# Cross-attention on eight cores: the sums of two bias vectors made by GpSimd in place of TensorE

### What does this kernel compute?

```python
def layer_norm(x, gamma, beta):
    mu = jnp.mean(x, axis=-1, keepdims=True)
    var = jnp.mean(jnp.square(x - mu), axis=-1, keepdims=True)
    return (x - mu) * jax.lax.rsqrt(var + EPS) * gamma + beta

text_p = jnp.einsum('bld,dh->blh', H_l, W_text) + b_text      # (16, 512, 512)
audio_p = jnp.einsum('bsd,dh->bsh', H_a, W_audio) + b_audio   # (16, 512, 384) x (384, 512)
Q = layer_norm(text_p, g1, beta1)
K = layer_norm(audio_p, g2, beta2)
V = audio_p
scores = jnp.einsum('blh,bsh->bls', Q, K) / sqrt(512)
alpha = jax.nn.softmax(scores, axis=-1)
H_hyper = jnp.einsum('bls,bsh->blh', alpha, V)
H_hyper = jnp.einsum('blh,hk->blk', H_hyper, W_out) + b_out
return layer_norm(H_hyper + H_l, g_out, beta_out)
```

### What was edited?

The sum over the partitions is made by GpSimd's `partition_all_reduce` into a new SBUF tile `b_totals`, once `b_sums` is there. TensorE's product with ones is gone, and with it the splitting of batch 1's first chunk and TensorE's wait for the mean; all chunks run in plain order. VectorE reads `b_totals` in place of R[3], and does so behind the `lo` parts of all three audio chunks.

```diff
-        b_sums, b_mean = sb("b_sums", [P, 2]), sb("b_mean", [P, 2])
+        b_sums, b_totals, b_mean = sb("b_sums", [P, 2]), sb("b_totals", [P, 2]), sb("b_mean", [P, 2])
...
-            def project_audio(b, k, cs=range(KH), between=lambda n: None):
+            def project_audio(b, k):
...
-                    between(n)
-                    for c in cs:
+                    for c in range(KH):
...
-            def sum_biases():
-
-                pe.wait_ge(s_bsums, 2)
-                nc.tensor.matmul(R[3][:, 0:2], ones[:, :], b_sums[:, :], start=True, stop=True).then_inc(s_btotal, 1)
...
-            def biases_summed_first(n):
-                if n == 1:
-                    sum_biases()
-
-            project_audio(0, 0)
-            project_audio(1, 0, range(KH - 1), between=biases_summed_first)
-            pe.wait_ge(s_bmean, 1)
-            project_audio(1, 0, (KH - 1,))
-            project_audio(0, 1)
-            project_audio(1, 1)
-            project_audio(0, 2)
-            project_audio(1, 2)
+            for k in range(KD):
+                project_audio(0, k)
+                project_audio(1, k)
...
             first_audio_lo(0)
+            first_audio_lo(1)
+            first_audio_lo(2)
             dve.wait_ge(s_btotal, 1)
-            nc.vector.tensor_scalar(b_mean[:, :], R[3][:, 0:2], -1.0 / H, None, ALU.mult).then_inc(s_bmean, 1)
-            first_audio_lo(1)
+            nc.vector.tensor_scalar(b_mean[:, :], b_totals[:, :], -1.0 / H, None, ALU.mult).then_inc(s_bmean, 1)
             dve.wait_ge(s_bmean, 1)
             centre_biases()
-            first_audio_lo(2)
...
             pool.wait_ge(s_const, 2)
+            pool.wait_ge(s_bsums, 2)
+            nc.gpsimd.partition_all_reduce(b_totals[:, :], b_sums[:, :], P, bass.bass_isa.ReduceOp.add).then_inc(s_btotal, 1)
```

### What did one profiled run look like?

How to read it: one execution, slowest core, us unless ns; L and a number is a source line. 1 busy time by engine, 2 the same in 40 slices (tenths; PEclk the granted TensorE clock), 3 DMA queues, 4 the chain that set the end, 5 groups by cost and what they waited for, 6 DMA issues and landing times.

```text
span 140.6 us, 1635 instructions; the slowest of 8 cores (123.0 to 140.6 us)
## 1 busy us (share of the span) xinstructions
PE 132.8 (94%) x557; PEld 112.4 (80%) x557; DVE 91.1 (65%) x156; ACT 82.1 (58%) x169; POOL 44.6 (32%) x47
## 2 busy tenths in 40 slices
PE   7999999999999999999999999999999999999910
PEld 7888888888888888888888988888888988888900
DVE  0539945986399786199876688899433584214780
ACT  4489609996699560689472445695553521822530
POOL 2000000004000000993000049999594002675830
PEclk9998888888888888888888888888888888888875
DMA  5999999970000000049600097000004000011124
GB/s 140 173 324 299 304 161 285 373 248 19 0 0 0 0 0 5 0 102 311 259 0 0 23 99 234 22 0 0 0 1 150 3 0 0 0 75 75 75 87 137
DMA packets 6630, 13.99 MB, mean 100 GB/s; under 512 B 864, under 2 KB 1632, under 8 KB 6368
## 3 DMA queue, kind: packets, MB, share of 16 engines
q1 hardware_dynamic: 6480, 13.78, 33.9%
q10 hardware_dynamic: 144, 0.13, 0.5%
HBM read 11.81 MB, written 2.10 MB: 99 GB/s over the span
## 4 chain that ended last, share of the span: by engine, by line
PE 91%; DMA 2%; ACT 1%; DVE 1%; DVEq 0%; issue 0%
PE bank L257 36%; PE bank L284 14%; PE bank L443 12%; PE bank L304 9%; PE bank L367 7%; PE bank L390 3%; PE bank L340 3%; DMA k_raw<-in_w_audio 2%; PE bank L531 2%; PE bank L349 1%; PE bank L421 1%; DVE xT_in L909 1%; PE bank L422 1%; PE bank L425 1%; PE bank L327 1%; PE bank L324 1%
## 5 line engine op out<-in xcount | busy, mean ns | idle before, releaser
L1073 POOL TENSOR_TENSOR text_rstd<-text_var_eps,consts 128x4 f32<-128x4 f32 x2 | 2.0, 1014 | 38.9 <-ACT text_var_eps L582 38.9
L1073 POOL TENSOR_TENSOR audio_rstd<-audio_var_eps,consts 128x4 f32<-128x4 f32 x2 | 2.9, 1454 | 32.2 <-ACT audio_var_eps L582 32.2
L597 ACT ACTIVATE probs<-bank,s_bias 128x512 f32<-128x512 f32 x8 | 5.5, 686 | 11.2 <-DVE s_bias L839 11.2
L837 DVE TENSOR_REDUCE s_max<-bank 128x1 f32<-128x512 f32 x8 | 5.5, 692 | 8.2 <-PE bank L257 8.2
L775 DVE TENSOR_TENSOR cT_lo<-bank,cT_hi 128x512 fp32r<-128x512 f32 x6 | 4.2, 692 | 8.6 <-ACT cT_hi L539 8.6
L443 PE MATMUL bank<-wv_hi,cT_hi 128*128 128x512 f32 x21 | 9.2, 437 | 0.0
L443 PE MATMUL bank<-wv_lo,cT_hi 128*128 128x512 f32 x21 | 9.1, 433 | 0.0
L443 PE MATMUL bank<-wv_hi,cT_lo 128*128 128x512 f32 x21 | 9.1, 433 | 0.0
L539 ACT ACTIVATE cT_hi<-bank 128x512 fp32r<-128x512 f32 x6 | 3.6, 599 | 9.0 <-PE bank L257 7.0
L831 DVE SCALAR_TENSOR_TENSOR qT_lo<-q_raw,cols,qT_hi 128x512 fp32r<-128x512 f32 x8 | 8.8, 1131 | 0.0
L257 PE MATMUL bank<-pT_hi,c_hi 128*128 128x512 f32 x20 | 8.8, 438 | 0.0
(11 more groups left out here) (179 smaller groups left out, 392.1 us busy)
## 6 DMA issues: line engine op xcount, KB each, us to landing
c_in<-in_ctx_rows SPq DMA_DIRECT2D x2, 768.0 KB, 9.5
y<-in_w_out SPq DMA_DIRECT2D x4, 256.0 KB, 7.5
q_raw<-in_w_text SPq DMA_DIRECT2D x4, 256.0 KB, 11.5
xT_in<-in_x_cols SPq DMA_DIRECT2D x4, 256.0 KB, 12.0
probs<-in_x_cols SPq DMA_DIRECT2D x4, 256.0 KB, 11.3
y<-in_x_rows SPq DMA_DIRECT2D x1, 1024.0 KB, 9.1
xT_in<-in_x_rows SPq DMA_DIRECT2D x1, 1024.0 KB, 11.0
out_rows<-y SPq DMA_DIRECT2D x4, 256.0 KB, 2.5
```

Of the source, the lines that this page charges most:

```text
L597: nc.scalar.activation(probs[:, t, :], scores_bank[b][t][:, :], ACT.Exp, scale=SCALE, bias=s_bias[:, t:t + 1], accum_out=p_sum[:, t:t + 1] ...
L837: nc.vector.reduce_max(s_max[:, t:t + 1], scores_bank[b][t][:, :], AX.X).then_inc(s_smax, 1)
L1073: nc.gpsimd.tensor_tensor(side.rstd[:, :], side.var[:, :], consts[:, MINUS_HALF, :], ALU.pow).then_inc(side.rstd_made, 1)
```

### How long did it take before?

| | |
|---|---|
| time of the slowest core, median of 3 runs | 127.07 us (126.67 to 127.7) |
| span of the profiled execution, slowest core (core 3) | 140.6 us |
| spans and granted TensorE clock of cores 0, 1 | 123.1 us at 0.994, 123.0 us at 0.989 |
| spans and granted clock of cores 2 to 7 | 138.0 to 140.6 us at 0.812 to 0.835 |
| slowest core: PE, DVE, ACT, POOL busy | 94%, 65%, 58%, 32% of the span |
| slowest core, chain that ended last | PE 91%, DMA 2%, ACT 1%, DVE 1% |

### What did the forecast say?

TensorE was taken to bound the kernel where the change acts; removing the bias sum's passes frees 0.14 us and GpSimd's sum stays hidden. 127.07 - 0.14 = 126.9 us, range 126.1 to 128.4 us.

### Did it help?

The edit saved 0.55% of the run time.

| | before | after |
|---|---|---|
| time of the slowest core, median of 20 runs each | 126.76 us | 125.96 us |
| ratio to before | | 0.9945 (95% interval 0.9926 to 0.9964) |
| profiled execution, slowest core | span 140.6 us | time 126.24 us, span 124.1 us, the granted clock of all cores 0.981 to 0.994 |

The account below looks back on a forecast made before the run.

Parts of the forecast that it names:

- TensorE bounds the kernel here: From 5.7 us to past 22 us, TensorE's matmuls were said to stand end to end and bound the kernel.
- the removed product is on the path: The bias sum's two tiny passes in TensorE's row; taking them out was forecast as the whole gain on the path, 0.14 us.
- the product costs 0.14 us: TensorE's bias sum, from its first pass at 9.20 us to the next projection matmul at 9.34: 0.14 us freed.
- GpSimd's sum would be hidden: Input at 7.3 us, VectorE needing totals at 14.3: up to 7.0 us hidden; only over about 9.1 us stops TensorE.
- The forecast's way to a slower kernel: Sum with code loading takes 12 us, ends at 19.3; TensorE stalls 2.9 us before the weight product: 130.0 us.
- nothing else would move by more than 0.2 us: Everything besides TensorE's freed passes and GpSimd's added sum was claimed to move by at most 0.2 us.
- The base: The time before the change from which the forecast subtracted its gain: 127.07 us.

### Why was the prediction wrong?

The measured gain of 0.7 us has two parts, and the forecast saw about half of the smaller one. About 0.25 us is TensorE's product, which stood in a row of matmuls without a gap. The larger part, 0.45 us, is the main cause: it lies outside the cores' spans and came with the mere presence of one more wait and instruction on GpSimd, by a mechanism that stays open.

- **That TensorE bounds the kernel here, and that the removed product is on the path: right.** From batch 1's first audio matmul to the weight product TensorE took 13.83 to 13.90 us with the product on 39 of 42 profiled cores, and 13.60 or 13.61 us without it on 35 of 40 (granted clock 0.98 or more on all of them). With the product gone and nothing added to GpSimd the mean span of the cores was 123.10 us, against 123.38 us before, and the ratio to before was 0.9965 (0.9929 to 1.0), ten executions that alone would not settle it.
- **That the product costs 0.14 us: too small.** The forecast took only the time from its start (9.20 us) to the next matmul's start (9.34 us). The three matmuls behind it took 10.11 - 9.34 = 0.77 us in place of 0.68 us, which the profile of before showed in their busy time too, 0.94 us for three, where three elsewhere read 0.84 or 0.85. Together 0.23 us, and a product of the same size that waited for nothing cost the same 0.24 us of the stretch.
- **That GpSimd's sum would be hidden, with 2 to 7 us from its input to its end: right.** It took 3.8 us on core 0 (input at 7.85 us, end at 11.69 us), of which the row of the sum is only 0.68 us; VectorE asked for it at 14.40 us and did not wait. Over the forty cores of the five profiled executions with this sum it took 2.5 to 7.6 us, and only one core was over 7. The forecast's way to a slower kernel, a sum of 12 us and 130.0 us in all (129.8 us with the 0.14 us taken off), did not come. The Trainium skill (GPSIMD Engine Reference, Instruction dispatch) says that the first call of a freshly loaded kernel costs about 6 us for loading, with no instruction of the profile for it. The trace shows a delay without an instruction of its own, but a shorter one: the sum's row starts 3.2 us behind its last input, put down to "issue" (2.1 to 3.8 us over the eight cores). Two small GpSimd records that belong to the sum's line, MODIFY_POOL_CONFIG, stand at 1.8 and 1.9 us, so a part of the loading may lie ahead of the input; no run here shows it.
- **That nothing else would move by more than 0.2 us: wrong, and the largest error.** The time of a run less the span of its slowest core was 2.50 to 2.69 us in every run of the kernel before and 2.07 to 2.23 us in every run of the changed kernel. The orders of TensorE and VectorE are not the reason: with the unused GpSimd sum put into the kernel before it was 2.10 to 2.20 us, and that kernel ran at 0.995 (0.9917 to 0.9984) of before, though it does more work (0.2 us of that gain lies in its spans and is not explained). Nor is the kind of the instruction: a GpSimd addition of 128x2 in place of the sum left it at 2.14 to 2.27 us. Nor the new tile: allocated alone, it was 2.53 to 2.68 us and the ratio 1.002. With the GpSimd addition alone put into the kernel before it was 2.12 to 2.24 us, and with GpSimd's sum and its wait taken out of the changed kernel it was back at 2.51 to 2.67 us. The forecast gave no reason for putting this term at nothing.
- **The base.** The forecast started from 127.07 us, the median of three runs; with 20 runs it was 126.76 us. From there 126.76 - 0.24 - 0.45 = 126.07 us, beside the measured 125.96 us. With the product's 0.14 us alone the forecast of 126.9 us was bound to lie above, and 125.96 us fell under its range.

The rival explanation, that TensorE stood waiting for bias vectors that landed late on one of eight cores, fell twice. With that wait put back into the changed kernel and no product, the ratio stayed 0.9948 (0.9918 to 0.9979). With the vectors on a queue of their own in the kernel before, the bias sums began at 6.48 us and not 8.15 us on core 1, and the ratio was 1.0018 (0.999 to 1.0047).

What stays open: by what mechanism one more wait and instruction on GpSimd take 0.45 us off, and whether it does so ahead of the first recorded instruction or behind the last. The traces begin and end with those, and do not show it. The Trainium skill (Runtime: NRT & Kernel Launch, Terms) says that the runtime puts sequences of barriers and register loads around a kernel; no trace here shows whether the 0.45 us lies in them. The wait and the instruction were never parted, no instruction was added to another engine, and how the effect depends on the number of added instructions or on their place was not tried. The kernel with the GpSimd addition alone also had spans 0.25 us longer than before (8 runs), which left its total at 0.9993 (0.9951 to 1.0036); over the 26 runs of all three kernels that keep TensorE's product and have one more GpSimd instruction, the spans are those of before (123.39 against 123.38 us) and the time is 0.34 us lower, with a standard error of about 0.12 us. Kernel by kernel the mean time was 0.76, 0.21 and 0.05 us below that of before beside it, so how much of the 0.45 us reaches the whole time differs between them, and why is not shown.

### What carries over to other kernels?

Price a small operation inside a gapless row of matmuls by the start of the matmuls well behind it, not by its own row: here the pair took 0.14 us and its followers another 0.09 us. Before a gain of half a per cent is put down to what was changed, part the time into the slowest core's span and the rest; if the rest moved, run the kernel before with a harmless instruction in the same stream as a control. The mean span over the eight cores is less noisy than the slowest one, but it does not settle 0.25 us for a single kernel: three kernels with the same TensorE work had 123.17, 123.35 and 123.64 us over 7 to 11 runs. The stretch in the trace, 13.84 against 13.60 us, settled it.

### What did the runs show of the hardware that was not expected?

- One wait and one instruction more on GpSimd, in a gap of 28 us, changed the time outside the spans from 2.50 to 2.69 us to 2.07 to 2.27 us, without an exception in the 94 runs of the kernel before and the 94 runs of the six kernels with such an instruction; the 34 runs of the three other kernels without one had 2.51 to 2.68 us.
- GpSimd's sum of 128x2 over the partitions had a row of 0.41 to 0.78 us, while it took 2.5 to 4.4 us from the last input to the end over the eight cores of the profiled execution. In the other kernels with it one core took 7.6 us. A GpSimd addition of 128x2 had a row of 0.19 to 0.63 us and started 0.2 us behind its input.
